# FFN of an adaLN block by one level of Strassen's recursion, with the low-rank correction applied to the tokens

## The diff under test

The FFN runs in 8 units of 512 tokens (two halves of 256) by the Winograd form of Strassen's recursion: instead of 8 products of half size (256 tokens, depth 512, 512 outputs) there are 7, five of them on sums of token blocks or weight blocks. Some products are accumulated in PSUM on top of others (P11B on P11, P12B on P12, P21 on P22). VectorE forms the token sums (SS), the weight sums (WS) once for all batches, and the sums of results (C6, CQ, C22, C12, C21). Split token blocks go through a ring of three. The seven split weight blocks stay in SBUF. The low-rank correction and the bias are no longer in the weight: step U multiplies the tokens by the batch's adapter A in float32 (64 weight columns, 256 tokens), and one matmul of depth 128 in each of four products of a unit adds the result times B, with the bias in the same rows. The normalisation moves from VectorE to ScalarE. GpSimd does the gate and the residual add. Output tiles have a ring of three, and the last one is finished by VectorE in two halves (CL).

```diff
@@ constants
+GROUP = 64
+HALF = 2 * P
+UNITS = 2 * B
+RING = 3
+P11, P11B, P12, P6, P22, P12B, P21 = range(7)
+PRODUCTS = 7
+FIRST_OF = {P11: "C11", P6: "C6", P12: "C12", P22: "C21"}
@@ PE_ORDER: one unit of after (g = 1)
+    ("F", (0, 6, 1), "A", None), ("U", (1, 0), "D", ("C12", 0)),
+    ("U", (1, 1), "B", ("T", 3, 0)), ("F", (1, 0, 0), "C", ("T", 3, 1)), ("F", (1, 0, 1), "C", None),
+    ("F", (1, 1, 0), "C", None), ("F", (1, 1, 1), "C", None), ("F", (1, 2, 0), "A", ("C21", 0)),
+    ("F", (1, 2, 1), "A", None), ("T", (4, 0), "D", ("U", 1, 0)), ("F", (1, 3, 0), "C", ("C11", 1)),
+    ("T", (4, 1), "B", ("U", 1, 1)), ("F", (1, 3, 1), "C", None), ("F", (1, 4, 0), "D", ("T", 4, 0)),
+    ("F", (1, 4, 1), "D", None), ("F", (1, 5, 0), "A", None), ("F", (1, 5, 1), "A", None),
+    ("T", (5, 0), "B", ("T", 4, 1)), ("F", (1, 6, 0), "D", None), ("T", (5, 1), "C", ("C6", 1)),
+    ("F", (1, 6, 1), "D", None), ("U", (2, 0), "A", ("C12", 1)), ("PP", (1, 0), "B", ("T", 5, 0)),
@@ TensorE
-                elif what == "W":
-                    b, n = i
-                    h, cp = n // 4, n % 4
-                    pe.wait_ge(picked_made, 2 * (b + 1))
-                    for cc in range(2):
-                        ct = 2 * cp + cc
-                        last = nc.tensor.matmul(ps[:, cc * BANK:(cc + 1) * BANK], a_used[:, ct * P:(ct + 1) * P],
-                                                b_used[:, h * BANK:(h + 1) * BANK], start=True, stop=True)
-                    last.then_inc(lora_done, 1)
+                elif what == "U":
+                    g, r = i
+                    pe.wait_ge(h_affine, 4 * (2 * (2 * g + r) + 2))
+                    pe.wait_ge(a_made, 2 * (g // 2) + 2)
+                    for ct in range(CT):
+                        q = GROUP * (ct % 2)
+                        last = nc.tensor.matmul(ps[q:q + GROUP, 0:HALF], a_used[:, ct, :], hf_block(r, ct // 4)[:, ct % 4, :],
+                                                start=ct < 2, stop=ct >= CT - 2)
+                    last.then_inc(u_done, 1)
                 elif what == "F":
-                    b, j, h, p, s = i
-                    if s == 0:
-                        pe.wait_ge(w2_lo_made, 8 * b + 4 * h + 4)
-                        pe.wait_ge(h_lo_made, 2 * (4 * b + 2 * j + p + 1))
-                    t = s // 2
-                    for ct in range(4 * (s % 2), 4 * (s % 2) + 4):
-                        last = product3(ps[:, t * BANK:(t + 1) * BANK],
-                                        both(h_hi[j], h_lo[j], ct, slice((2 * p + t) * P, (2 * p + t + 1) * P)),
-                                        both(w2_hi[h], w2_lo[h], ct, slice(None)), ct == 0, ct == CT - 1)
-                    if s == 1 and is_last(b, j, h, p):
-                        last.then_inc(f_half_done, 1)
-                    if s == 3:
-                        last.then_inc(f_done, 1)
+                    g, product, t = i
+                    slot = ring_no(g, product) % RING
+                    if t == 0:
+                        pe.wait_ge(ring_lo_made, ring_no(g, product) + 1)
+                        if g == 0:
+                            pe.wait_ge(w2_lo_made, 2 * W2_SPLITS.index(product) + 2)
+                    if product == P11B:
+                        pe.wait_ge(p11_copied, 2 * g + t + 1)
+                    elif product == P12B and t == 0:
+                        pe.wait_ge(q_made, g + 1)
+                    elif product == P21 and t == 0:
+                        pe.wait_ge(c22_made, g + 1)
+                    out = ps[:, t * BANK:(t + 1) * BANK]
+                    r, k = {P11B: (0, 0), P12B: (0, 1), P22: (1, 1), P21: (1, 2)}.get(product, (None, None))
+                    begins = product in FIRST_OF
+                    for ct in range(4):
+                        last = product3(out, both(ring_hi[slot], ring_lo[slot], ct, slice(t * P, (t + 1) * P)),
+                                        both(w2_hi[product], w2_lo[product], ct, slice(None)), begins and ct == 0,
+                                        ct == 3 and product in (P11, P12, P6))
+                    if r is not None:
+                        if t == 0:
+                            pe.wait_ge(u_made, 2 * g + r + 1)
+                            pe.wait_ge(b_made, 3 * (g // 2) + k + 1)
+                        last = nc.tensor.matmul(out, u_rows[:, r, t * P:(t + 1) * P], b_used[:, k, :], start=False, stop=True,
+                                                skip_group_check=True)
+                    last.then_inc(f_done, 1)
@@ SyncE: weight blocks, loaded once
+                elif what == "LW2":
+                    n = i[0]
+                    if n in (P11, P12):
+                        sp.wait_ge(k_done, 4 * B)
+                        sp.wait_ge(q_done, 4 * B)
+                        sp.wait_ge(v_done, 4 * B)
+                    elif n == P6:
+                        sp.wait_ge(s_done, QT * B)
+                    elif n in (P11B, P22):
+                        sp.wait_ge(pv_done, 4 * B)
+                    else:
+                        sp.wait_ge(o_done, QT * B)
@@ VectorE
-                elif what == "NM":
...
-                elif what == "HL2":
...
-                elif what == "FG":
...
-                elif what == "FA":
...
+                elif what == "SS":
+                    g, product = i
+                    b = g // 2
+                    a11, a12, a21, a22 = hf_block(0, 0), hf_block(0, 1), hf_block(1, 0), hf_block(1, 1)
+                    slot = ring_no(g, P12) % RING
+                    s_first = ring_f[slot][:, :, :]
+                    if product == P12:
...
+                        nc.vector.tensor_tensor(s_first, a21, a22, ALU.add).then_inc(s_made, 1)
+                    elif product == P22:
...
+                        nc.vector.tensor_tensor(a21, a11, a21, ALU.subtract).then_inc(s_made, 1)
+                    elif product == P6:
...
+                        nc.vector.tensor_tensor(a11, s_first, a11, ALU.subtract).then_inc(s_made, 1)
+                    else:
...
+                        nc.vector.tensor_tensor(a12, a12, a11, ALU.subtract).then_inc(s_made, 1)
+                elif what == "CQ":
+                    g = i[0]
+                    dve.wait_ge(u2_made, g + 1)
+                    if g == 0:
+                        dve.wait_ge(residual_made, QT * B)
+                    else:
+                        dve.wait_ge(y_made, out_no(g - 1, "C22") + 1)
+                    nc.vector.tensor_tensor(q_sum[:, :, :], ps[:, :].rearrange("p (t n) -> p t n", t=2), u_sum[:, :, :],
+                                            ALU.add).then_inc(q_made, 1)
+                elif what in ("C12", "C21"):
+                    g = i[0]
+                    dve.wait_ge(f_done, f_count(g, P12B if what == "C12" else P21, 1))
+                    dve.wait_ge(u2_made, g + 1)
+                    dve.wait_ge(y_made, out_no(g, "C11" if what == "C12" else "C12") + 1)
+                    nc.vector.tensor_tensor(s_sum[:, :, :], ps[:, :].rearrange("p (t n) -> p t n", t=2), u_sum[:, :, :],
+                                            ALU.add).then_inc(c12_made if what == "C12" else c21_made, 1)
@@ GpSimd
+                elif what == "GA":
...
+                        gate = gate_bc[:, h * BANK:(h + 1) * BANK].unsqueeze(1).to_broadcast([P, 2, BANK])
+                        nc.gpsimd.tensor_tensor(part[:, :, :], part[:, :, :], gate, ALU.mult).then_inc(y_gated, 1)
+                        pool.wait_ge(y_gated, gated + 1)
+                    pool.wait_ge(ld_res[slot], 16 * (k // RING + 1))
+                    nc.gpsimd.tensor_tensor(res[slot][:, :, :], res[slot][:, :, :], part[:, :, :], ALU.add).then_inc(y_made, 1)
```

More of the change, by code:

```diff
@@ L29 @@
 STATS = 5
-ROWS = 4
-GA_ROW, BO_ROW, GB_ROW, BIAS_ROW = range(ROWS)
+ROWS = 3
+GA_ROW, BO_ROW, GB_ROW = range(ROWS)
 NL, RANK = 3, 16
@@ L36 @@
 LAST = B - 1
+GROUP = 64
[5 more added lines that the diff above has]
+FIRST_OF = {P11: "C11", P6: "C6", P12: "C12", P22: "C21"}
+W11, W12, W21, W22 = range(4)
 def host_constants():
@@ L47, in host_constants @@
             sel_half[32 * q + b, B * (q % 2) + b] = 1
-    pick = np.zeros((2, P, P), np.float32)
-    which = np.full((P, 1), -1, np.float32)
+    pick = np.zeros((P, P), np.float32)
+    which = np.full((P, 2), -1, np.float32)
+    which[:, 1] = 0
+    one, z_neg, b_neg = (np.zeros((P, 1), np.float32) for _ in range(3))
+    for g in range(2):
+        for copy in range(3):
+            for r in range(RANK):
+                to = GROUP * g + RANK * copy + r
+                for part in range(2):
+                    for n in range(NL):
+                        pick[LO_ROW * part + RANK * n + r, to] = 1
+                if copy == 1:
+                    z_neg[to] = -1
+                if copy == 2:
+                    b_neg[to] = -1
+        for k in range(2):
+            to = GROUP * g + 3 * RANK + k
+            one[to] = 1
+            z_neg[to] = 1
+            if g == 0:
```

(281 more changed lines are left out.)

352 lines of the change are left out of this document (188 added, 164 removed), and 513 rows, old and new, of tables (ACT_ORDER, DVE_ORDER, PE_ORDER, POOL_ORDER).

## What the kernel has to compute

```python
mod = (_silu(c) @ wmod).reshape(4, 6, 1, -1)          # sa, ca, ga, sb, cb, gb
h = _layernorm(x) * (1 + ca) + sa                     # x: (4, 1024, 1024) float32
x = x + ga * attn(h, Wqkv, bqkv, Wo, bo)              # one head of 256
h = _layernorm(x) * (1 + cb) + sb
y = einsum('bsd,od->bso', h, weight) + bias           # weight: (1024, 1024)
lo = einsum('bsr,bor->bso', einsum('bsd,brd->bsr', h, A[b]), Bw[b])   # rank 16, adapter by batch
x = x + gb * (y + where(use_lora[b], lo, 0))
```

## Where the time went without the edit

| | before |
|---|---|
| device time, median of 3 (lowest to highest) | 1035.11 us (1034.94 to 1036.31) |
| span of the profiled execution | 1032.8 us |
| TensorE matmuls, busy | 1007.9 us, 98% (5213) |
| TensorE weight loads, busy | 830.4 us, 80% |
| VectorE | 659.0 us, 64% (830) |
| ScalarE | 312.8 us, 30% (468) |
| GpSimd | 235.5 us, 23% (181) |
| DMA | 180.23 MB, mean 175 GB/s |
| chain that ended last | TensorE 95%, DMA 2%, VectorE 1%, SyncE's queue 1% |

### Profiler output for the unedited kernel

One profiled execution on the slowest core, in us unless ns is written; L12 is line 12 of the kernel. 1 busy time (PEld: TensorE's weight loads), 2 busy tenths in 40 slices (PEclk: granted clock), 3 DMA queues, 4 the chain that ended last, 5 costly groups with the idle time before them and its releaser, 6 DMA issues.

```text
span 1032.8 us, 13028 instructions
## 1 busy us (share of the span) xinstructions
PE 1007.9 (98%) x5213; PEld 830.4 (80%) x5213; DVE 659.0 (64%) x830; ACT 312.8 (30%) x468; POOL 235.5 (23%) x181
## 2 busy tenths in 40 slices
PE   4999999999999999999999999999999999999996
PEld 3867678889888888889898788888888888888885
DVE  5966767598543685543858557866686687477622
ACT  2424334132431322422253423413441433143300
POOL 0000000423202122020312033343333323232411
PEclk9999999999999999999999999999999999999998
DMA  9997764765104353033344146646562755464321
GB/s 365 404 332 287 262 229 145 282 233 191 49 8 165 114 204 122 1 117 129 142 156 140 47 153 234 229 145 222 190 213 92 249 171 183 137 228 154 113 79 65
DMA packets 54428, 180.23 MB, mean 175 GB/s; under 512 B 5872, under 2 KB 6432, under 8 KB 54368
## 3 DMA queue, kind: packets, MB, share of 16 engines
q1 hardware_dynamic: 45152, 146.33, 41.4%
q0 software_dynamic: 9072, 33.03, 8.5%
q10 hardware_dynamic: 144, 0.03, 0.0%
HBM read 145.72 MB, written 33.64 MB: 174 GB/s over the span
## 4 chain that ended last, share of the span: by engine, by line
PE 95%; DMA 2%; DVE 1%; SPq 1%; ACT 0%; issue 0%; DVEq 0%; ACTq 0%
PE pairA L1420 8%; PE pairA L1421 8%; PE pairA L1422 8%; PE pairD L1420 7%; PE pairD L1421 7%; PE pairD L1422 7%; PE pairC L1420 7%; PE pairC L1421 7%; PE pairC L1422 7%; PE pairB L1420 6%; PE pairB L1422 6%; PE pairB L1421 6%; DMA w_raw<-in_wqkv 2%; PE pairB L1625 1%; PE pairB L1552 1%; PE pairC L1465 1%
## 5 line engine op out<-in xcount | busy, mean ns | idle before, releaser
L956 POOL TENSOR_TENSOR res<-res,row_bc 128x1024 f32<-128x1024 f32 x32 | 83.7, 2627 | 87.7 <-DMA res<-x_dram 79.0
L943 POOL TENSOR_TENSOR xr<-xr,row_bc 128x1024 f32<-128x1024 f32 x32 | 81.4, 2551 | 90.4 <-DMA xr<-in_x 89.9
L1420 PE MATMUL pairD<-w_hi,h_hi 128*128 128x256 f32 (+1 forms) x256 | 87.0, 340 | 0.0
L1421 PE MATMUL pairD<-w_lo,h_hi 128*128 128x256 f32 (+1 forms) x256 | 86.6, 338 | 0.0
L1422 PE MATMUL pairD<-w_hi,h_lo 128*128 128x256 f32 (+1 forms) x256 | 86.3, 337 | 0.0
L948 POOL DMA_DIRECT2D x_dram<-xr x32 | 18.2, 568 | 259.2 <-DVE xr L1326 259.2
L1117 ACT ACTIVATE w_hi<-w_sum 128x1024 fp32r<-128x1024 f32 x32 | 33.9, 1059 | 118.9 <-DVE w_sum L1370 118.6
L1421 PE MATMUL pairA<-w_lo,h_hi 128*128 128x256 f32 (+1 forms) x192 | 65.0, 338 | 0.0
L1420 PE MATMUL pairA<-w_hi,h_hi 128*128 128x256 f32 (+1 forms) x192 | 64.8, 338 | 0.0
L1422 PE MATMUL pairA<-w_hi,h_lo 128*128 128x256 f32 (+1 forms) x192 | 64.8, 337 | 0.0
L1420 PE MATMUL pairC<-w_hi,h_hi 128*128 128x512 f32 x160 | 63.1, 394 | 0.0
(11 more groups left out here) (358 smaller groups left out, 2551.9 us busy)
## 6 DMA issues: line engine op xcount, KB each, us to landing
wm<-in_wmod SPq DMA_DIRECT2D x40, 512.0 KB, 5.6
xr<-in_x SPq DMA_DIRECT2D x34, 512.0 KB, 3.9
z_cols<-in_x_cols SPq DMA_DIRECT2D x32, 512.0 KB, 6.1
x_dram<-xr POOLq DMA_DIRECT2D x32, 512.0 KB, 3.2
xs<-x_dram SPq DMA_DIRECT2D x32, 512.0 KB, 4.4
w2t<-in_w2t SPq DMA_DIRECT2D x32, 512.0 KB, 4.4
res<-x_dram SPq DMA_DIRECT2D x32, 512.0 KB, 6.4
out_y<-res POOLq DMA_DIRECT2D x31, 512.0 KB, 3.2
```

The source lines that it names most:

```text
L943: nc.gpsimd.tensor_tensor(xt, xt, row_bc[:, :], ALU.add).then_inc(residual_made, 1)
L956: nc.gpsimd.tensor_tensor(rt, rt, row, ALU.add).then_inc(residual2_made, 1)
L1420: nc.tensor.matmul(out, left[0], right[0], start=first, stop=False, skip_group_check=True)
L1421: nc.tensor.matmul(out, left[0], right[1], start=False, stop=False, skip_group_check=True)
```

## A guess before measuring

The prediction took TensorE to bound the kernel where the change acts. TensorE saves 28.8 us and the hand-over costs 3 us: 1035.1 - 28.8 + 3 = 1009 us, range 1000 to 1022.

## Measured

The kernel now needs 1.6% more time.

| | before | after |
|---|---|---|
| device time, median | 1035.48 us | 1052.22 us (1051.76 to 1053.12) |
| ratio, 95% interval | | 1.0163 (1.0148 to 1.0177) |
| span of the profiled execution | 1032.8 us | 1049.6 us |
| TensorE matmuls, busy | 1007.9 us (5213) | 1002.4 us (5277) |
| VectorE | 659.0 us | 680.4 us |

The change made the kernel 1.6% slower. I had forecast 2.5% faster.

A forecast was written before the change was run, and what follows sets the result against it.

The forecast's parts named there:

- TensorE bounds the FFN: In the FFN, TensorE is never idle while VectorE is busy 67.70 of a hundred us, so time follows TensorE's work.
- VectorE's share at 32 of 45 us: Per FFN unit, VectorE was estimated busy 32 us of TensorE's 45 us, the share of before.
- 192 products of 0.226 us less, 43 us: FFN products of 512 columns fall from 1536 to 1344, taking 43.4 us off TensorE.
- The low-rank weight out, the low-rank rows in: -14.7 and +14.5 us: In the FFN, 32 pairs forming the low-rank weight go (14.7 us); 64 matmuls adding low-rank rows come (14.5 us).
- The token step, 14.8 us: Step U's 128 float32 matmuls of 256 columns by 64 weight columns, estimated 0.115 us each, add 14.8 us.
- side case: If step U's 64-column matmuls don't overlap in pairs, 15 us more gives 1024 us.
- 3 us for preparing the weight blocks at the hand-over: Preparing seven weight blocks at the attention's end, 24 VectorE passes, costs TensorE 3 us.
- The end about as long: The kernel's end, 10 us after the last product before the change, stays about as long.
- The rival that I named: TensorE waits on running accumulations, 4.5 us in each of eight units, 36 us, giving 1042 us; slower overall had chance 0.05.

## Afterwards

### Why the prediction was wrong

**The main cause.** The change took 38 us of products off TensorE, but it gave more than that back, in two places. The low-rank step on the tokens costs 29.4 us of TensorE, and I had set 14.8. And the hand-over from the attention to the FFN has two stalls that the kernel before didn't have, on ScalarE waiting for loads. With the two stalls taken out the kernel took 1033.7 us, against 1052.2 with them and 1035.4 before: the stalls cost 18.5 us, and what is left of the change is worth 1.7 us. That kernel also leaves out the load, sums and split of two of seven weight blocks, so a part of the 18.5 us may be their work and not their lateness; no run separates the two. With three quarters of the low-rank step cut as well it took 1023.4 us. Of the 43 us between forecast and measurement about 15 are the price of the low-rank step and about 21 the hand-over: 18.5 us of stalls, and 6.7 us of smaller waits that stay without them, where the kernel before had 1 us and I had allowed 3. The rest is smaller: the products saved 38 us and not 43, and the end grew by 3.3 us.

**TensorE bounds the FFN.** Right for the changed kernel: from 700 us on TensorE never waits. But when three quarters of the low-rank step were cut, 21 us of TensorE work, the time fell by 10 us only. Of 2.6 us taken out per unit 1.5 came through; TensorE waited for sums of VectorE and for normalised tokens instead. So the serial chain lies close behind TensorE. I had put VectorE's share at 32 of 45 us and concluded from the share. The share was right (VectorE was busy for 222.7 of the 310 us from 700 us on); it doesn't tell how close the chain is.

**192 products of 0.226 us less, 43 us.** The term was a little too large. 1536 took 355.0 us, 0.231 each, and without the two late weight blocks 1344 took 316.7 us: 38 us saved. The first product matmul behind a plain float32 group takes 0.32 to 0.34 us from its start to the next one's, against 0.23, and the new order has 34 such places where the old had 11, which makes 2 us. Some 1.5 us of the 316.7 are matmuls at the lower clock.

**The low-rank weight out, the low-rank rows in: -14.7 and +14.5 us.** Right within a microsecond: 15.9 us went and 15.4 came.

**The token step, 14.8 us. This step failed.** I priced it by a line of the trace before: 48 float32 matmuls of 256 columns by 32 weight columns in 2.77 us, 0.058 us each. But that line is a loop of 24 matmuls in the program; a float32 matmul leaves two records. The right price by the same line is 2.77/24 = 0.115 us with four column groups at once, and 0.23 us with two, times 128: 29.5 us. The trace of the changed kernel has 256 records and 29.4 us. The forecast had the same 15 us in a side case, matmuls that don't overlap in pairs, but that was not what happened: in the trace the records of this step start two at a time, 0.01 us apart, and the next two 0.22 us later; in the line of before they start four at a time, 0.22 us after the last four. The Trainium skill, FP8 and Floating Point Precision, TensorE Precision Notes, says that true float32 takes four passes through the array. By that 256 columns at 2.4 GHz would be an estimated 0.43 us alone and 0.21 us with two groups at once; the trace's 0.22 to 0.23 us agrees.

**3 us for preparing the weight blocks at the hand-over. This step failed too, and by more.** TensorE waited 19.8 us between 540 and 700 us, where the kernel before waited about 1 us from 525 us on, and ran slow behind the two longest waits. In the first stall, 9.42 us, SyncE had issued three loads of 1 MB for weight blocks ahead of the small low-rank inputs. ScalarE stood 12.67 us for one of these inputs and could not begin the softmax that TensorE needed. Turning the order round, with nothing left out, gave 9.5 us. In the second, of 4.78 us, ScalarE stood 8.83 us for a weight block whose memory is freed only by the last attention product, ahead of the activation that frees the PSUM pair for the next transposes. Without the two late blocks the time fell 9.0 us. I had counted the passes of the new weight work, 24 of them, and not asked what each in-order engine stands behind while a load is on its way. No engine was short of time around the first stall, where VectorE was busy for 26 of 50 us. In the 16 us up to 671 us, which hold the wait of the second, it was busy for 7.3, and only in the 12 us behind them for 11.7.

**The slow clock.** Each stall also cost TensorE's clock. It was full until TensorE stood. In the 8 us behind the first stall the granted clock was 0.68 on average, in the 12 us from 671 us it was 0.57, a mean of the levels of 1.2 and 2.4 GHz; matmuls started 0.43 us apart and then 0.23 again. Against the same matmuls in the kernel without the stalls that is about 2 us behind the first stall and 3 us around the second. The forecast had nothing for it.

The matmuls behind the first stall, in the timeline of TensorE, after:

```profile
574.55 1.94 PE L1848 MATMUL pairD<-consts,probs 128*128 128x128 f32 x8 [9.42 <-ACT probs L1235]
576.14 0.78 PE L1643 MATMUL pairC<-k_hi,q_hi 128*128 128x512 f32 x1
...
577.14 0.63 PE L1645 MATMUL pairC<-k_hi,q_lo 128*128 128x512 f32 x1
577.57 0.63 PE L1643 MATMUL pairC<-k_hi,q_hi 128*128 128x512 f32 x1
...
579.41 0.40 PE L1645 MATMUL pairC<-k_hi,q_lo 128*128 128x512 f32 x1
579.64 0.39 PE L1643 MATMUL pairC<-k_hi,q_hi 128*128 128x512 f32 x1
```

**The end about as long.** Not quite: it grew from 9.5 to 12.8 us behind the last matmul. VectorE's last gate pass waits 2.29 us for GpSimd, which takes 3.42 and 3.21 us for the tile before:

```profile
1032.23 3.42 POOL L1055 TENSOR_TENSOR s_sum<-s_sum,gate_bc 128x1024 f32<-128x1024 f32 x1 [0.16 <-DVE s_sum L1617]
...
1035.73 3.21 POOL L1058 TENSOR_TENSOR res<-res,s_sum 128x1024 f32<-128x1024 f32 x1
1039.03 0.69 DVE L1632 TENSOR_TENSOR s_sum<-pairB,gate_bc 128x512 f32<-128x512 f32 x1 [2.29 <-POOL res L1058]
```

This was read from the trace and not tried by itself.

**The rival that I named,** a wait in every unit on accumulations, 36 us in all, didn't come: from 700 us on the changed kernel has no wait of TensorE at all. With three quarters of the low-rank step cut, 2.1 us of waits on sums of VectorE did appear.

### What to carry to other kernels

Before a duration per record is multiplied by a count from the program, hold the records of that row against the loop that issues them: here float32 matmuls counted twice and a price came out at half. Where a stage is prepared during the one before, go through each engine's list for the first instruction that waits for a load, and read what stands behind it; here two such instructions of 1 us and what came with them cost 18.5 us, and moving the small loads ahead of the large ones gave back 9.5. A saving on the bounding engine comes through only as far as the chain behind it leaves room, which the busy shares don't show: here 10 of 21 us.

### What was not expected of the hardware

VectorE's passes with two operands in SBUF are stretched while GpSimd works on SBUF. The timeline of VectorE and GpSimd after step U in unit 2, after:

```profile
703.13 2.39 POOL L1055 TENSOR_TENSOR s_sum<-s_sum,gate_bc 128x1024 f32<-128x1024 f32 x1 [1.18 <-DVE s_sum L1617]
703.21 3.40 DVE L1560 TENSOR_TENSOR hf<-hf 128x1024 f32<-128x1024 f32 x1 [0.17 <-PE pairB L1889]
705.60 3.27 POOL L1058 TENSOR_TENSOR res<-res,s_sum 128x1024 f32<-128x1024 f32 x1
```

The subtraction begins 0.08 us behind GpSimd's gate pass and ends 1.09 us after it; then GpSimd's next pass takes 3.27 us in place of 2.4. With three quarters of step U (the low-rank product on the tokens) cut, the same pair came the other way round:

```profile
702.15 1.21 DVE L1560 TENSOR_TENSOR hf<-hf 128x1024 f32<-128x1024 f32 x1
702.32 3.31 POOL L1055 TENSOR_TENSOR s_sum<-s_sum,gate_bc 128x1024 f32<-128x1024 f32 x1 [1.17 <-DVE s_sum L1617]
```

The subtraction began first and took 1.21 us, and the gate pass took 3.31. In both, the one that begins first runs on, and the other ends as late as if it had waited for it. The Trainium skill, SBUF — State Buffer, section "SBUF: two separate sides", says that GpSimd and a VectorE operation with two SBUF inputs contend for a pair of ports that is locked for the whole instruction; these rows agree. From 700 to 1010 us of the changed kernel 26 passes of VectorE with both operands in SBUF began inside one of GpSimd's gate or residual passes, and they took 1.53 to 3.44 us; the others of their kind took 1.17 to 1.23. Four sums with one operand in PSUM began inside one too and took 1.23 us. Which pass is hit depends on where it falls. These are three lines of the changed kernel from 700 to 1010 us:

```profile
L1564 DVE TENSOR_TENSOR hf<-ring_f,hf 128x1024 f32<-128x1024 f32 x7 | 19.2, 2747 | 0.0
L1560 DVE TENSOR_TENSOR hf<-hf 128x1024 f32<-128x1024 f32 x7 | 16.5, 2358 | 8.4 <-PE pairC L1889 6.0 <-PE pairB L1889 2.4
...
L1577 DVE TENSOR_TENSOR ring_lo<-ring_f,ring_hi 128x1024 fp32r<-128x1024 f32 x7 | 8.6, 1225 | 0.7
```

With three quarters of step U cut, the pass of L1560 fell to 1.21 us and the split of L1577 rose to 3.25; with the gate pass out as well the split was back at 1.23. The move of gate and residual to GpSimd thus costs VectorE time that doesn't show as more instructions.
